# Query and key parts kept once in memory, and four stack buffers in attention

**Trace summary.** The page is one execution under the profiler, slowest core; times in us unless marked ns, Lnnn a source line. Parts: engine busy times, 40 slices in busy tenths (PEclk is TensorE's granted clock), DMA queues, the critical chain, the costliest instruction groups (busy, mean ns, idle before and its releaser), DMA issues. The chain is left out here.

```text
span 3653.7 us, 50380 instructions
## 1 busy us (share of the span) xinstructions
PE 2571.3 (70%) x13164; PEld 1455.8 (40%) x13165; DVE 1893.5 (52%) x5124; ACT 1025.2 (28%) x1897; POOL 546.9 (15%) x494
## 2 busy tenths in 40 slices
PE   5577777767528477777799995636594547877787
PEld 3233334554325133333366664424362323333355
DVE  2566644532235577777555553894122436666543
ACT  2244542211111133333322211112131214444343
POOL 0000000140130343342200000333204000000111
PEclk9699987878759677767799997865797768898898
DMA  8411213022237311010000002001212551111000
GB/s 223 105 47 48 54 36 112 25 64 72 64 112 144 76 36 35 24 35 26 33 1 1 0 1 93 0 0 34 75 55 57 119 119 35 35 46 35 12 0 23
DMA packets 155524, 192.69 MB, mean 53 GB/s; under 512 B 19574, under 2 KB 138022, under 8 KB 154374
## 3 DMA queue, kind: packets, MB, share of 16 engines
q1 hardware_dynamic: 129606, 162.85, 17.1%
q0 software_dynamic: 13824, 16.93, 1.7%
q10 hardware_dynamic: 11968, 11.54, 0.9%
HBM read 108.21 MB, written 82.96 MB: 52 GB/s over the span
## 5 line engine op out<-in xcount | busy, mean ns | idle before, releaser
L1023 ACT ACTIVATE stage_E<-stage_S 128x513 f32<-128x513 f32 x800 | 470.4, 600 | 721.7 <-PE stage_S L859 370.3
L802 PE MATMUL stage_slot<-stage_KS,stage_QS 120*128 120x256 bf16 (+2 forms) x1280 | 427.9, 352 | 300.7 <-DMA stage_KS<-k_stacks 126.7
L934 DVE TENSOR_REDUCE stage_mx<-stage_slot 128x1 f32<-128x512 f32 (+2 forms) x768 | 362.5, 510 | 147.5 <-PE stage_slot L802 138.0
L802 PEld LDWEIGHTS stage_slot<-stage_KS,stage_QS 120*128 120x128 bf16 x1280 | 127.0, 103 | 632.4 <-DVE stage_mx L934 206.8
L859 PE MATMUL stage_S<-stage_QS,stage_KS 128*128 128x257 bf16 (+1 forms) x1536 | 329.1, 307 | 18.2 <-ACT stage_E L1023 14.0
L778 PE MATMUL stage_AV<-stage_E,stage_VG 128*32 128x257 f32 (+1 forms) x3072 | 290.4, 468 | 15.7 <-ACT stage_E L1023 13.4
L2185 PE MATMUL stage_gu<-stage_xT,FW 128*128 128x342 f32 x816 | 254.2, 455 | 0.0
L930 DVE CUSTOM_DVE_ANT_0 stage_scr<-stage_slot,stage_G 128x257 f32<-128x257 f32 (+1 forms) x512 | 205.5, 423 | 91.1 <-PE stage_slot L802 80.2
L859 PEld LDWEIGHTS stage_S<-stage_QS,stage_KS 128*128 128x128 bf16 x1536 | 136.6, 106 | 117.9 <-ACT stage_E L1023 52.3
L2185 PEld LDWEIGHTS stage_gu<-stage_xT,FW 128*128 128x128 f32 x816 | 155.1, 192 | 68.0 <-issue 2.6
L298 PE MATMUL stage_tr<-ident,stage_ln_xn 114*128 114x114 f32 x144 | 32.9, 406 | 208.7 <-DVE stage_ln_xn L223 208.7
(11 more groups left out here) (293 smaller groups left out, 3991.8 us busy)
## 6 DMA issues: line engine op xcount, KB each, us to landing
q_stacks<-stage_part SPq DMA_DIRECT2D x72, 256.5 KB, 6.5
k_stacks<-stage_part SPq DMA_DIRECT2D x72, 256.5 KB, 7.7
stage_QS<-q_stacks SPq DMA_DIRECT2D x48, 384.8 KB, 4.3
stage_KS<-k_stacks SPq DMA_DIRECT2D x48, 384.8 KB, 5.2
stage_VG<-v_rows SPq DMA_DIRECT2D x48, 256.0 KB
stage_xs<-x_slots SPq DMA_DIRECT2D x44, 256.0 KB, 2.8
y_slots<-stage_ys ACTq DMA_DIRECT2D x44, 256.0 KB, 2.2
v_rows<-stage_vs SPq DMA_DIRECT2D x48, 228.0 KB
```

The lines of the kernel that those rows point to most:

```text
L802: e.matmul(ps[0:qn, 0:hw], QS[r1][0:RP, j, q0:q0 + qn], KS[r1][0:RP, j, h0:h0 + hw], start=True, stop=True).then_inc(slot_ready, 1)
L934: e.tensor_reduce(mx[0:qn, i, j, h:h + 1], ps[0:qn, 0:hw], AX.X, ALU.max)\
L1023: e.activation(E[(r * NC + c) % 2 * GH + j][0:cn, :], S2[(r * N2 + s) % 2][0:cn, W0:W0 + T], ACT.Exp, scale=HD ** -0.5).then_inc(e_ready, 1)
```

**Starting point.**

| | before |
|---|---|
| median of three runs (lowest, highest) | 3645.64 us (3639.68, 3648.52) |
| profiled execution, its own time / its span | 3655.7 us / 3653.7 us |
| TensorE matmul / VectorE / ScalarE busy | 2571.3 / 1893.5 / 1025.2 us |
| DMA, whole span | 192.69 MB, 53 GB/s |
| 30 to 141 us, the first `stage_qkv` | TensorE busy 70.66 us, granted clock 0.82, DMA share 0.75 |
| 2865 to 2981 us, the third `stage_qkv` | TensorE busy 73.03 us, granted clock 0.82, DMA share 0.72 |
| 142 to 480 us, of the first `stage_attn` | TensorE busy 255.56 us, granted clock 0.91 |
| 1245 to 1800 us, of the second | TensorE busy 415.88 us, granted clock 0.73 |
| 2990 to 3430 us, of the third | TensorE busy 343.82 us, granted clock 0.88 |

**Task.**

```python
qkv = (jnp.einsum('bysd,ed->byse', x, w_qkv) + b_qkv).reshape(B, S, 16, 48).transpose(0, 2, 1, 3)
q, k, v = jnp.split(qkv, 3, axis=-1)
logits = jnp.einsum('bhqd,bhkd->bhqk', q, k) / math.sqrt(16)
attn = jax.nn.softmax(logits, axis=-1)
vals = jnp.einsum('bhqk,bhkd->bhqd', attn, v)
...
h = h + linear_attention(layernorm(h)); h = h + ffn(layernorm(h))   # and so on, layer by layer
```

**Change tried.** The stacks in device memory hold each part once (3 in place of 6), so `stage_qkv` issues three stores where it issued six, and the load in `stage_attn` makes the six slots with three DMAs for queries and three for keys. There are four stack buffers in place of two, the loads of queries and keys run ahead of those of the values, and the first of them is no longer behind the tables and the wait for VectorE's fills. The loop over units is unrolled by four in place of two. The rows behind the 96 go from 32 to 8; their constants for the keys are written by ScalarE, and the zero fill of the query rows is gone. Room comes from two bias tables that now lie in the weight tile of the projections, and from the tile of zeros: the clearing of the expert slots (one DMA of 10,240 KB) moves from ahead of the norm and linear-attention stages into the latter, behind the load of its mask.

```diff
-SLOTS_Q = (1, 1, 2, 2, 1, 3)
-SLOTS_K = (1, 2, 1, 2, 3, 1)
+NPART = 3
@@ stage_qkv
-                            for s in range(NSLOT):
+                            for s in range(NPART):
                                 e.dma_start(dst[:, :, s].rearrange("m b p t -> b p m t")[b],
-                                            parts[qk][slots[s] - 1][:, :, :]).then_inc(half[qk], 16)
+                                            parts[qk][s][:, :, :]).then_inc(half[qk], 16)
@@ stage_attn
-            RA = R1 - R0
+            RA = 2 * GH
+            R1 = R0 + RA
+            NW = 4
-            QS = [st.sb(f"QS{r}", [P, GH, T], BF16) for r in range(2)]
+            QS = [st.sb(f"QS{w}", [P, GH, T], BF16) for w in range(NW)]
...
-                D1 = st.sb("D1", [P, 2 * T - (T - QCH[-1][0])])
-                D2 = st.sb("D2", [P, 2 * T - (T - QCH[-1][0])])
+                D1, D2 = (ATW[:, kb, 0:T + QCH[-1][0]] for kb in range(KB))
...
-                    def load(i, r, again):
-                        if again:
-                            e.wait_ge(s2_ready, (2 * i + r - 1) * N2)
-                        for dst, src in ((QS, QSD), (KS, KSD)):
-                            e.dma_start(dst[r][0:R0, :, :], src.rearrange(
-                                "m b s (d g j) t -> (m b) (s d) g j t", d=HD, j=GH)[i, :, r]).then_inc(loaded[r], 16)
+                    def load_qk(u, i, r, w):
+                        if isinstance(u, int) and u < NW:
+                            pass
+                        else:
+                            e.wait_ge(s2_ready, (u - NW + 1) * N2)
+                        for dst, src, many in ((QS, QSD, ((0, 1, 3), (1, 1, 2), (2, 1, 1))),
+                                               (KS, KSD, ((0, 3, 1), (0, 2, 1), (0, 1, 1)))):
+                            rows = src.rearrange("m b s (d g j) t -> (m b) s d g j t", d=HD, j=GH)[i, :, :, r]
+                            p0 = 0
+                            for s0, n, times in many:
+                                p1 = p0 + n * times * HD
+                                part = rows[s0:s0 + n] if times == 1 else rows[s0:s0 + 1].to_broadcast([times, HD, GH, T])
+                                e.dma_start(dst[w][p0:p1, :, :], part.rearrange("s d j t -> s d (j t)")).then_inc(loaded[w], 16)
+                                p0 = p1
...
+                    load_qk(0, 0, 0, 0)
+                    if alibi:
+                        e.dma_start(D1[:, :], a["alibi_q"]).then_inc(tables_in, 16)
+                        ...
+                    load_qk(1, 0, 1, 1)
                     if over:
                         e.wait_ge(own, 2)
+                    load_v(0, 0, 0)
+                    load_v(1, 0, 1)
+                    load_qk(2, 1, 0, 2)
+                    load_qk(3, 1, 1, 3)
+                    with e.Fori(0, NU // NW - 1) as i:
+                        for m in range(NW):
+                            load_v(NW * i + 2 + m, 2 * i + 1 + m // 2, m % 2)
+                            load_qk(NW * i + NW + m, 2 * i + 2 + m // 2, m % 2, m)
@@ TensorE, pass 1
-                                    e.wait_ge(loaded[r1], LD * (pair1 + 1))
+                                    e.wait_ge(loaded[w1], LD * (quad1 + 1))
@@ VectorE, ahead of the units
-                        e.memset(VL[r][:, :], 0.0)
-                        e.memset(QS[r][R0:R1, :, :], 0.0)
-                        e.tensor_copy(KS[r][R0:R1, :, :], hot[R0:R1, :, :].to_broadcast([RA, GH, T])).then_inc(own, 1)
+                        e.memset(VL[r][:, :], 0.0).then_inc(own, 1)
@@ ScalarE, ahead of the units
+                    for w in range(NW):
+                        e.activation(KS[w][R0:R1, :, :], hot[R0:R1, :, :].to_broadcast([RA, GH, T]), ACT.Copy).then_inc(kh_ready, 1)
@@ stage_linear, SyncE
                     e.dma_start(mask[:, :, :], a["kv_mask"]).then_inc(mask_in, 16)
+                    e.wait_ge(zero_made, 1)
+                    e.dma_start(XSD.rearrange("(n p) d -> p n d", p=P),
+                                zero[:, :].rearrange("p (o d) -> p o d", o=1).to_broadcast([P, MAX_TILES, D])).then_inc(slots_zero, 16)
+                    e.wait_ge(slots_zero, 16)
@@ the row of stages
-        stage_load(prefetch_attn(1, "lin"), clear_slots)
+        stage_load(prefetch_attn(1, "lin"))
```

More of the change, by code:

```diff
@@ L105, in build @@
         MIOT = sb("MIOT", [1, MAX_TILES])
-        zero = sb("zero", [P, D])
         MLOW = sb("MLOW", [TP, 2 * TP])
-        QSD = nc.dram_tensor("q_stacks", [KB, B, NSLOT, P, T], BF16, kind="Internal").ap()
-        KSD = nc.dram_tensor("k_stacks", [KB, B, NSLOT, P, T], BF16, kind="Internal").ap()
+        QSD = nc.dram_tensor("q_parts", [KB, B, NPART, P, T], BF16, kind="Internal").ap()
+        KSD = nc.dram_tensor("k_parts", [KB, B, NPART, P, T], BF16, kind="Internal").ap()
         XSD = nc.dram_tensor("x_slots", [MAX_TILES * SLOTS, D], F32, kind="Internal").ap()
@@ L411, in stage_qkv @@
             NV = len(QCH)
-            SLOT_DMA = 16 * NSLOT
+            SLOT_DMA = 16 * NPART
             ORDER = [("qk", 0), ("qk", 1), ("v", 0), ("qk", 2), ("v", 1), ("qk", 3)] + [("v", c) for c in range(2, NV)]
@@ L537, in stack_out @@
                         def stack_out(qk):
-                            dst, slots = ((QSD, SLOTS_Q), (KSD, SLOTS_K))[qk]
+                            dst = (QSD, KSD)[qk]
                             e.wait_ge(p3_ready, 2 + 4 * b + 2 * qk + 2)
@@ L592, in stage_attn @@
             R0 = NSLOT * HD
-            R1 = P
-            RA = R1 - R0
-            RP = R1 - 2 * GH
-            PA = RA // GH - 2
+            RA = 2 * GH
+            R1 = R0 + RA
+            NW = 4
             MT = ((0, 2), (2, NQ))
-            QS = [st.sb(f"QS{r}", [P, GH, T], BF16) for r in range(2)]
-            KS = [st.sb(f"KS{r}", [P, GH, T], BF16) for r in range(2)]
+            QS = [st.sb(f"QS{w}", [P, GH, T], BF16) for w in range(NW)]
+            KS = [st.sb(f"KS{w}", [P, GH, T], BF16) for w in range(NW)]
             VG = [st.sb(f"VG{r}", [P, NC - over, GH * VW]) for r in range(2)]
@@ L608, in stage_attn @@
             mx = st.sb("mx", [P, NQ, GH, 2])
-            M = st.sb("M", [P, NQ, RA // GH, GH])
+            M = st.sb("M", [P, NQ, 2, GH])
             m1 = st.sb("m1", [P, NQ, GH], BF16)
-            ML = st.sb("ML", [P, RA // GH, GH])
+            ML = st.sb("ML", [P, 2, GH])
             over_rows = st.sb("over_rows", [P, GH + 1])
@@ L631, in stage_attn @@
             C0 = QCH[-1][0]
-            loaded = [st.sem(f"loaded{r}") for r in range(2)]
+            loaded = [st.sem(f"loaded{w}") for w in range(NW)]
             v_loaded = [st.sem(f"v_loaded{r}") for r in range(2)]
@@ L643, in stage_attn @@
             hot_ready = st.sem("hot_ready")
+            kh_ready = st.sem("kh_ready")
             own = st.sem("own")
@@ L659, in steps, with middle @@
             def steps(e, step):
[L661 to L667, removed]
+                def middle(u, m, i):
+                    step(u, m % 2, 2 * i + m // 2, m % NW, i + m // NW, slots_before(u, True), True, True, True)
+                step(-1, 1, -1, NW - 1, -1, slots_before(-1, False), True, False, False)
+                step(0, 0, 0, 0, 0, slots_before(0, False), True, True, False)
+                with e.Fori(0, NU // NW - 1) as i:
+                    for m in range(1, NW + 1):
+                        middle(NW * i + m, m, i)
+                for m in range(1, NW - 1):
+                    middle(NU - NW + m, m, NU // NW - 1)
+                step(NU - 1, 1, NU // 2 - 1, NW - 1, NU // NW - 1, slots_before(NU - 1, False), False, True, True)
+                step(NU, 0, NU // 2, 0, NU // NW, slots_before(NU, False), False, False, True)
             P0, P1 = 3 if alibi else 4, N2 - 2
@@ L701, in plan, with maxima_rows @@
                 return out
-            def maxima_rows(copy, r, ps, i0, i1):
+            def maxima_rows(copy, w, ps, i0, i1):
                 q0, q1 = QP[i0][0], sum(QP[i1 - 1])
-                return copy(QS[r][R0:R1, :, q0:q1], ps[0:RA, 0:q1 - q0].rearrange("p (o t) -> p o t", o=1)
+                return copy(QS[w][R0:R1, :, q0:q1], ps[0:RA, 0:q1 - q0].rearrange("p (o t) -> p o t", o=1)
                             .to_broadcast([RA, GH, q1 - q0]))
@@ L711, in _ @@
                 def _(e):
-                    e.dma_start(hot[R0:R1, :, :], a["hot"]).then_inc(hot_ready, 16)
+                    e.dma_start(hot[R0:R1, :, :], a["hot"][P - R0 - RA:P - R0]).then_inc(hot_ready, 16)
                     e.dma_start(over_rows[:, :], a["over_rows"]).then_inc(hot_ready, 16)
[L714 to L719, removed]
@@ L720, in load @@
-                    def load(i, r, again):
-                        if again:
-                            e.wait_ge(s2_ready, (2 * i + r - 1) * N2)
-                        for dst, src in ((QS, QSD), (KS, KSD)):
-                            e.dma_start(dst[r][0:R0, :, :], src.rearrange(
```

(84 more changed lines are left out.)

**After the run.** The kernel now needs 2.9% less time.

The kernel takes 3540.39 us (median; 3523.93 to 3544.37), against 3644.8 us for the kernel before on the same chip: a ratio of 0.9706, 95% interval 0.9673 to 0.9739, or 104.4 us less. The profiled execution took 3544.37 us, its span is 3542.6 us, 111.1 us under the span before.

| | before | after | less |
|---|---|---|---|
| first `stage_qkv` | 114.3 | 81.4 | 32.8 |
| second `stage_qkv` | 134.2 | 127.8 | 6.4 |
| third `stage_qkv` | 116.1 | 81.8 | 34.3 |
| first `stage_attn` | 376.3 | 349.3 | 27.0 |
| second `stage_attn` | 581.9 | 594.6 | -12.7 |

What follows compares the result with a forecast made beforehand. The prediction took projection to be bound by stores and saw TensorE wait 126.7 us for stacks in attention. Its gains, 45 + 22 + 45 + 10 + 14 = 136 us, less 12 us for the clock, gave 3522 us, range 3475 to 3575 us.

Steps and rivals of the forecast that it cites:

- Projection: Projection stages: called bound by their stores; halving the stores of parts was to save 45 us and 22 us.
- waits for value rows: Projection stages: of 54.2 us that VectorE waits for stores, halved stores take most away, estimated 45 us.
- drains: Projection stage ends: three waits of some 15 us until the store queue empties, about half removed, 22 us.
- Waits for stacks in attention: Attention steps: four buffers remove 63.7 us of TensorE waits; part returns as VectorE and ScalarE waits, 45 us counted.
- Fewer rows: Attention matmuls: no term for rows read; only the smaller fills and unrolled code were named, counted as nothing.
- take back 12 us for the clock: Attention stages: denser work may lower the granted clock, 0.73 to 0.91, costing 12 us of the gain.
- Starts: Attention stage starts: about 10 us gained together, most in the third; in the second, bias tables still hold VectorE.
- Linear attention: Linear-attention stage: VectorE's 17.19 us wait for a mask queued behind 10,240 KB of zeros goes, say 14 us.
- The strongest way to the other side: Attention: lower clock grows TensorE's 1015 busy us by 16%, 162 us, giving about 3672 us; slower overall had chance 0.03.

**Why the prediction was right on the total and wrong inside attention.**

The forecast was 3522 us, about 124 us less; measured were 3540.39 us, 104.4 us less. The main cause of the gain that was left is the halved stores of the projection stages, 73.5 us of the 111.1 us between the two traces. Four buffers gained more than that in attention, 89.6 us when they were changed alone, with six slots still in memory and 32 rows behind them, and that kernel took 3533.5 us, about as little as the whole change. But two other parts of the change gave most of these 89.6 us back: the fewer rows behind the stacks 56.4 us, the loads of parts 6.2 us. That the total came out near the forecast is in part luck, as errors of both signs met in attention.

- *Projection.* The prediction took 45 us of waits for value rows and 22 us of drains, 67 us. Measured were 73.5 us: the waits for value rows went from 54.2 to 0.2 us, and the three drains, in which a stage's end waits for its stores, from 14.7, 14.4 and 15.2 to 9.2, 8.0 and 8.9 us, 18.2 us in sum. With six slots stored again and all else as changed, the stages took 63.7 us more. The other 10 us stay with six slots too, and no run says why.
- *Waits for stacks in attention.* The prediction said that four buffers remove the 63.7 us of waits inside the steps. They did: only three waits at the stage starts were left. It kept 45 us of them, expecting that waits for the other engines would take the rest. That was too low: with four buffers alone the attention stages took 1325.5 us in place of 1415.1. Of these 89.6 us, 5.9 lie ahead of the first maxima. Behind them TensorE's busy time fell too, from 1049.2 to 1017.9 us, as the granted clock did not fall but rose, from 0.93, 0.72 and 0.89 to 0.97, 0.73 and 0.94.
- *Fewer rows: the step that failed.* The prediction had no term for the rows that the matmuls read; it said only "The smaller fills and the unrolled code I count as nothing." Rows behind the stacks went from 32 to 8, so the matmuls read 96 and 104 rows in place of 120 and 128. With 32 rows put back and all else as changed, the attention stages took 1331.7 us in place of 1388.2, and the kernel 3490.0 in place of 3540.4 us. These 56.4 us go with TensorE's clock: 0.76 in place of 0.64 in the second stage, 0.95 in place of 0.85 in the third, at the same count of matmuls, with 79.5 us less busy time. The traces overstate it a little, as the medians are 50.4 us apart, and about 34 us by each kernel's ratio to the kernel before. The prediction did take back 12 us for the clock, but for denser work, and at 32 rows the denser work of four buffers had the higher clock, 0.73 against 0.72 and 0.94 against 0.89.
- *Starts: wrong in sign.* The prediction counted 10 us gained; the first maxima came 10.5 us later in sum. With whole stacks and 8 rows the first matmul came 6.3 to 6.5 us after a stage's first DMA, with six DMAs for parts 14.3 to 15.5 us. With one DMA of 16 rows for each slot, twelve for a unit, it came after 8.3 to 8.6 us and the kernel took 3515.7 us. A DMA whose outermost dimension, those of size 1 left out, is smaller than 16, a leading broadcast of a few copies for example, is confined to at most that many DMA engines, says the Trainium skill (DMA: Bandwidth & Descriptors, section Rules for kernel authors). The traces agree by the order of starts, 8.5 against 14.3 us in the third stage; no run here shows which engines moved the bytes.
- *Linear attention.* 14 us were counted for the mask behind the zeros; the wait of 17.19 us is gone and the stage is 8.6 us shorter. VectorE's first sum now waits for the first projection on TensorE, and comes 5.4 us after the stage's start in place of 14.1 us.

So the attention stages gained 26.9 us where the prediction had 45 and 10 less 12, 43 us. In the traces the sum closes: 1415.1 before, 1325.5 with four buffers alone, 1331.7 with parts loaded from memory as well, 1388.2 with the fewer rows as well.

The strongest way to the other side was said to be a falling clock. A falling clock is what took most of the gain away in attention, though less than the 162 us named there (TensorE's busy time behind the first maxima rose by 33.1 us, from 1049.2 to 1082.3), and it came with the fewer rows and not with denser work.

**What to carry to other kernels.**

Prefetching over more buffers is what made the cheaper store affordable here: with parts in memory, loaded by six DMAs for a unit, and only two buffers this kernel took 3935 us. When a change trims the contraction rows of matmuls, compare the granted clock of the stage before and after, even where the count and the columns of the matmuls stay; here 24 rows, zero in the data, were worth 34 to 50 us. Where one DMA repeats or gathers a few blocks, try one DMA for each block of 16 rows before judging the load by its bytes.

**What the runs showed of the hardware.**

- In the second attention stage the same count of matmuls in the same order had a granted clock of 0.64 when the scores read 96 and 104 rows and 0.76 when they read 120 and 128, the 24 added rows being zero (the small transposes of the maxima were widened with them). A second pair of kernels, with whole stacks loaded, showed 0.64 and 0.73. A single transposed score took 275 ns (median) with either count of rows; 30% of them took 350 ns or more with 104 rows, 17% with 128.
- Long holes came with a lower clock as well: with two buffers and waits of 371.1 us for parts, it was 0.61 in the third attention stage, against 0.85 with four.
- Loading the same bytes by twelve DMAs of 16 rows was faster to first use than by six DMAs of 16, 32 and 48 rows, 8.5 against 14.3 us in the third attention stage.
